# A sparse graph layer on one core: x kept on chip, a reordered end, and selection matrices built by GpSimd during the load

## The diff under test

x is loaded once into `x_all` and kept; before, it was loaded in parts for the transposes and again, at the end of the load, for the residual. The 56 selection matrices of the early visits are built by GpSimd, behind the gathers of their tile, under a semaphore of their own. The four diagonals of the late first visits are built by VectorE. The last tile's row sum is taken in three parts; the late gathers begin with the third segment; the ring of gathered rows has 24 places for 40, the diagonals 12 for 4; normalizations follow their sums two pairs later for five, and VectorE builds 12 late stages ahead for 8.

```diff
-RING = 40
+RING = 24
 S_RING = 20
-DIAGS = 4
+DIAGS = 12
+DIAG_AHEAD = 0
...
-U_AHEAD = 5
-S_AHEAD = 8
+U_AHEAD = 2
+S_AHEAD = 12
...
-    late = first[:2] + [(R, NS - 1) for R in rest] + first[2:] + [(R, NS - 1) for R in full]
+    late = [(R, NS - 1) for R in rest] + first + [(R, NS - 1) for R in full]
...
-    x_early = sb("x_early", [P, 2, BATCH, C])
+    x_all = sb("x_all", [P, TILES, C])
...
-                    if g >= 2:
-                        sp.wait_ge(xT_ps, BATCH // 2 * (g - 1))
                     load_x(g)
-            for part in range(2):
-                sp.wait_ge(sum_ok, TILES - 2 + part)
-                sp.wait_ge(find_ok, TILES - 2 + part)
...
-                    sp.dma_start(x_late(n, m).rearrange("p (t n) -> p t n", n=C),
-                                 x_v[:, ENDS[n]:ENDS[n] + m, :]).then_inc(xl_ld[part], 16)
...
-                if t < TILES:
+                if t == TILES - 1:
+                    act.wait_ge(sum_ok, t)
+                    for s in range(NS):
+                        act.wait_ge(raw_ld[t % RAW][s], 16 * (t // RAW + 1))
+                        first = STARTS[s] + s * K
+                        i = nc.scalar.activation(junk[:, first:first + WIDTHS[s] + K], seg_cols(t, s, K), ACT.Abs,
+                                                 accum_out=parts[:, s:s + 1]).then_inc(parts_ok, 1)
+                    act.wait_ge(parts_ok, NS)
+                elif t < TILES:
...
-            for k in range(PAIRS + U_AHEAD):
-                if k < PAIRS:
-                    sums_out(k)
-                if k >= U_AHEAD:
-                    normal(k - U_AHEAD)
+            turned = 0
+            for k in range(PAIRS):
+                sums_out(k)
+                for _ in range(2):
+                    if GROUPS_END[group_of[turned]][-1] <= k - U_AHEAD:
+                        normal(turned)
+                        turned += 1
+            for k in range(turned, PAIRS):
+                normal(k)
...
-                pe.wait_ge(spread_ok, built_upto[k])
+                if k < N_EARLY:
+                    pe.wait_ge(early_ok, built_upto[k])
+                else:
+                    pe.wait_ge(spread_ok, built_upto[k] - BUILT_EARLY)
...
+            def build_early(k):
+                nonlocal n_early
+                R, segs = stage_segs[k]
+                for s in segs:
+                    if n_early >= S_RING:
+                        pool.wait_ge(y_ps, stage_of[built[n_early - S_RING]] + 1)
+                    nc.gpsimd.tensor_scalar(spread[:, n_early % S_RING, :], lanes32[:, :],
+                                            lane_row[:, R * NS + s:R * NS + s + 1], None,
+                                            ALU.is_equal).then_inc(early_ok, 1)
+                    n_early += 1
...
                 for R, s in GATHERS[t]:
                     gather(R, s)
...
+                if t % 2 == 1 and t < TILES - 1:
+                    roots(t // 2)
+                if t + DIAG_AHEAD < TILES:
+                    for k in range(stages_at[t + DIAG_AHEAD], stages_at[t + DIAG_AHEAD + 1]):
+                        if k in first_no:
+                            make_diag(k)
+                        build_early(k)
...
                 gather(R, s)
-                if n >= 24 and tail_firsts:
-                    make_diag(tail_firsts.pop(0))
+                if n == 1:
+                    roots(PAIRS - 1)
...
-            n_built = 0
+            n_built = BUILT_EARLY
...
-                for _ in visits_of(t - 1):
-                    build(stage)
-                    stage += 1
...
+            for k in firsts[EARLY_DIAGS:]:
+                n, R = first_no[k], stage_segs[k][0]
+                dve.wait_ge(y_ps, firsts[n - DIAGS] + 1)
+                nc.vector.tensor_scalar(diag[:, n % DIAGS, :], ident[:, :], root[:, R:R + 1], None,
+                                        ALU.mult).then_inc(end_diag, 1)
```

More of the change, by code:

```diff
@@ L97, in sparse_path @@
     first_no = {k: n for n, k in enumerate(firsts)}
+    EARLY_DIAGS = sum(k < N_EARLY for k in firsts)
+    stages_at = [0]
+    for now in VISITS:
+        stages_at.append(stages_at[-1] + len(now))
+    BUILT_EARLY = sum(len(segs) for _, segs in stage_segs[:N_EARLY])
     built_upto = [max(built_at[R, s] for s in segs) + 1 for R, segs in stage_segs]
@@ L118, in sparse_path @@
     own_lane = sb("own_lane", [P, 1])
-    half_neg = sb("half_neg", [P, 4])
+    half_neg = sb("half_neg", [P, 8])
     zeros = sb("zeros", [1, C])
@@ L133, in sparse_path @@
     sums = sb("sums", [P, TILES])
+    parts = sb("parts", [P, NS + 1])
     deg = sb("deg", [P, TILES])
@@ L140, in sparse_path @@
     diag = sb("diag", [P, DIAGS, P])
-    HALF_X = TILES // 2
+    assert ENDS == list(range(TILES))
     xT_bank, h_even, h_odd, list_bank, *y_banks = [
@@ L150, in sparse_path @@
     raw_ld = [[sem(f"raw_ld{b}{s}") for s in range(NS)] for b in range(RAW)]
-    x_ld = [sem(f"x_ld{g}") for g in range(2)]
+    x_ld = [sem(f"x_ld{g}") for g in range(BATCHES)]
     w_ld = [sem(f"w_ld{k}") for k in range(2)]
     bias_ld, zero_st = sem("bias_ld"), sem("zero_st")
-    xl_ld = [sem(f"xl_ld{k}") for k in range(2)]
     row_st = [sem(f"row_st{t}") for t in range(TILES // 2)]
@@ L157, in sparse_path @@
     sum_ok, find_ok = sem("sum_ok"), sem("find_ok")
+    parts_ok, two_ok, end_diag = sem("parts_ok"), sem("two_ok"), sem("end_diag")
+    early_ok = sem("early_ok")
     deg_ok, pow_ok = sem("deg_ok"), sem("pow_ok")
@@ L172, in sparse_path @@
     group_of = {k: q for q, ks in enumerate(GROUPS_END) for k in ks}
-    def x_late(n, m=2):
-        b, first = (2, n) if n < HALF_X else (0, n - HALF_X)
-        return raw[:, b, first * C:(first + m) * C]
     def y_pair(k):
@@ L227, in load_x @@
             def load_x(g):
-                sp.dma_start(x_early[:, g % 2], x_v[:, g * BATCH:(g + 1) * BATCH, :]).then_inc(x_ld[g % 2], 16)
+                sp.dma_start(x_all[:, g * BATCH:(g + 1) * BATCH, :], x_v[:, g * BATCH:(g + 1) * BATCH, :]).then_inc(x_ld[g], 16)
             def load_w(s, w):
@@ L250, in _ @@
                 if t % BATCH == 0 and g < BATCHES:
-                    if g >= 2:
-                        sp.wait_ge(xT_ps, BATCH // 2 * (g - 1))
                     load_x(g)
-            for part in range(2):
-                sp.wait_ge(sum_ok, TILES - 2 + part)
-                sp.wait_ge(find_ok, TILES - 2 + part)
[L257 to L261, removed]
-                    sp.dma_start(x_late(n, m).rearrange("p (t n) -> p t n", n=C),
-                                 x_v[:, ENDS[n]:ENDS[n] + m, :]).then_inc(xl_ld[part], 16)
-                    n += m
             out_v = out.rearrange("(m v p) n -> m p v n", v=2, p=P)
@@ L317, in _ @@
             act.wait_ge(find_ok, TILES)
-            act.wait_ge(sum_ok, TILES)
             def sums_out(k):
@@ L342, in turn_x @@
                 g = 2 * m // BATCH
-                pe.wait_ge(x_ld[g % 2], 16 * (g // 2 + 1))
+                pe.wait_ge(x_ld[g], 16)
                 if m >= 1:
@@ L348, in turn_x @@
                         i = nc.tensor.transpose(xT_bank[:, (v * KC + k) * P:(v * KC + k + 1) * P],
-                                                x_early[:, g % 2, 2 * m % BATCH + v, k * P:(k + 1) * P], ident[:, :])
+                                                x_all[:, 2 * m + v, k * P:(k + 1) * P], ident[:, :])
                 i.then_inc(xT_ps, 1)
@@ L397, in add_rows @@
                 if k in first_no:
-                    pe.wait_ge(diag_ok, first_no[k] + 1)
+                    if k < N_EARLY:
+                        pe.wait_ge(diag_ok, first_no[k] + 1)
+                    else:
+                        pe.wait_ge(end_diag, first_no[k] - EARLY_DIAGS + 1)
                     nc.tensor.matmul(y_ps_of(k), diag[:, first_no[k] % DIAGS, :], bias_rows[:, :],
                                      start=False, stop=False, skip_group_check=True)
-                pe.wait_ge(spread_ok, built_upto[k])
+                if k < N_EARLY:
+                    pe.wait_ge(early_ok, built_upto[k])
+                else:
+                    pe.wait_ge(spread_ok, built_upto[k] - BUILT_EARLY)
                 for s in segs:
@@ L491, in make_diag, with degrees @@
                                         ALU.mult).then_inc(diag_ok, 1)
-            seen = 0
+            def degrees(m):
+                both = slice(2 * m, 2 * m + 2)
+                if m < PAIRS - 1:
+                    pool.wait_ge(sum_ok, 2 * m + 2)
+                    nc.gpsimd.tensor_scalar(deg[:, both], sums[:, both], 1.0 - NS * K, None, ALU.add).then_inc(deg_ok, 1)
+                else:
+                    pool.wait_ge(sum_ok, 2 * m + 1)
+                    nc.gpsimd.tensor_scalar(deg[:, 2 * m:2 * m + 1], sums[:, 2 * m:2 * m + 1], 1.0 - NS * K, None, ALU.add)
+                    pool.wait_ge(parts_ok, NS - 1)
+                    nc.gpsimd.tensor_tensor(parts[:, NS:NS + 1], parts[:, 0:1], parts[:, 1:2], ALU.add).then_inc(two_ok, 1)
```

(44 more changed lines are left out.)

## What the kernel has to compute

```python
A = adj + eye(4096)              # adj: 4096 x 4096 f32, about 2 ones per row
deg = A.sum(axis=1)
dinv = rsqrt(deg)
A = A * dinv[:, None] * dinv[None, :]
h = concat([x[:2048] @ weightr, x[2048:] @ weightd])   # x: 4096 x 256 f32
out = leaky_relu(A @ h + bias, 0.01)
y = layernorm(x + out, axis=-1)  # eps 1e-5
```

## Where the time went without the edit

| what | value |
|---|---|
| median of three runs | 302.55 us (301.39 to 306.61) |
| the profiled execution, time / span | 302.2 us / 300.6 us |
| busy: TensorE, VectorE, ScalarE, GpSimd | 178.8, 240.0, 179.3, 149.1 us |
| DMA | 97.36 MB, mean 324 GB/s |
| VectorE, find (L555), 96 | 150.7 us |
| VectorE, selection matrices (L604), 96 | 21.3 us |
| GpSimd, gathers (L480), 96 | 95.8 us |
| GpSimd, diagonals (L490), 32 | 20.4 us |

### Its profile

One profiled execution on the slowest core, in us unless ns is written; L12 is line 12 of the kernel. 1 busy time (PEld: TensorE's weight loads), 2 busy tenths in 40 slices (PEclk: granted clock), 3 DMA queues, 4 the chain that ended last, 5 costly groups with the idle time before them and its releaser, 6 DMA issues.

```text
span 300.6 us, 3083 instructions
## 1 busy us (share of the span) xinstructions
PE 178.8 (59%) x722; PEld 137.6 (46%) x722; DVE 240.0 (80%) x531; ACT 179.3 (60%) x209; POOL 149.1 (50%) x205
## 2 busy tenths in 40 slices
PE   1415516425337995366559949797697876560920
PEld 0313414324226884255438838585465543340810
DVE  1698499899989999969989997999417599699250
ACT  2457876976766868867866686878202345330271
POOL 6010100101276672710837766678877888888210
PEclk9999575577576999769759989789979999976675
DMA  7999999999999999999999999999943356354142
GB/s 230 405 415 425 411 414 423 411 418 412 408 413 414 398 407 413 407 409 419 415 401 410 404 396 410 397 405 361 358 159 104 97 150 181 90 158 119 45 142 99
DMA packets 36459, 97.36 MB, mean 324 GB/s; under 512 B 4052, under 2 KB 21079, under 8 KB 36439
## 3 DMA queue, kind: packets, MB, share of 16 engines
q1 hardware_dynamic: 27222, 80.36, 67.7%
q0 software_dynamic: 4608, 12.59, 13.2%
q10 hardware_dynamic: 4608, 4.20, 4.1%
HBM read 88.74 MB, written 8.39 MB: 323 GB/s over the span
## 4 chain that ended last, share of the span: by engine, by line
DMA 38%; DVE 15%; issue 15%; PE 10%; POOL 10%; ACT 6%; SPq 2%; ACTq 2%; DVEq 0%; POOLq 0%
DMA s_raw<-in_adj_dram 29%; DVE s_found L555 9%; DMA s_ring<-rows,s_lane_idx 6%; POOL s_ring L480 6%; PE s_bank L405 4%; PE s_bank L360 4%; DMA rows<-s_acc 2%; ACT s_junk L302 2%; PE s_bank L396 2%; POOL s_stats L517 2%; SPq L239 2%; ACT s_raw L329 2%; DVE s_spread L604 2%; POOL s_diag L490 1%; ACT s_acc L286 1%
## 5 line engine op out<-in xcount | busy, mean ns | idle before, releaser
L555 DVE FIND_INDEX8 s_found<-s_ones,s_raw 128x8 uint32<-128x1416 f32 (+1 forms) x96 | 150.7, 1582 | 0.0
L302 ACT ACTIVATE s_junk<-s_raw 128x4120 bf16<-128x4120 f32 x32 | 116.5, 3639 | 48.8 <-DMA s_raw<-in_adj_dram 48.8
L480 POOL DMA_INDIRECT s_ring<-rows,s_lane_idx x96 | 95.8, 998 | 29.4 <-issue 21.9
L360 PE MATMUL s_bank<-s_weights,s_x_cols 128*128 128x256 f32 x128 | 50.9, 568 | 64.2 <-ACT s_x_cols L279 41.1
L405 PE MATMUL s_bank<-s_ring,s_spread 128*128 128x256 f32 x192 | 63.7, 426 | 22.1 <-DMA s_ring<-rows,s_lane_idx 21.7
L360 PEld LDWEIGHTS s_bank<-s_weights,s_x_cols 128*128 128x128 f32 x128 | 35.7, 290 | 73.9 <-issue 62.0
L396 PE MATMUL s_bank<-s_acc,s_ident 128*128 128x256 f32 x160 | 53.0, 415 | 6.0 <-ACT s_acc L314 6.0
L405 PEld LDWEIGHTS s_bank<-s_ring,s_spread 128*128 128x128 f32 x192 | 37.4, 209 | 39.2 <-issue 18.6
L499 POOL TENSOR_SCALAR s_deg<-s_sums 128x2 f32<-128x2 f32 x16 | 4.1, 254 | 97.7 <-ACT s_junk L302 97.5
L396 PEld LDWEIGHTS s_bank<-s_acc,s_ident 128*128 128x128 f32 x160 | 32.4, 209 | 11.1 <-ACT s_acc L314 6.5
L324 ACT COPY s_raw<-s_bank 128x512 f32<-128x512 f32 x16 | 9.4, 585 | 40.1 <-PE s_bank L405 40.1
(11 more groups left out here) (62 smaller groups left out, 123.3 us busy)
## 6 DMA issues: line engine op xcount, KB each, us to landing
s_raw<-in_adj_dram SPq DMA_DIRECT2D x64, 704.0 KB, 11.9
s_raw<-in_adj_dram SPq DMA_DIRECT2D x32, 640.0 KB, 9.7
s_x_early<-in_x_dram SPq DMA_DIRECT2D x8, 512.0 KB, 11.0
rows<-s_acc ACTq DMA_DIRECT2D x32, 128.0 KB, 7.0
s_raw<-in_x_dram SPq DMA_DIRECT2D x2, 2048.0 KB, 18.0
out_dram<-s_raw SPq DMA_DIRECT2D x16, 256.0 KB, 2.3
s_ring<-rows,s_lane_idx POOLq DMA_INDIRECT x96, 5.8
s_weights<-in_L_gnn_weightr_dram SPq DMA_DIRECT2D x1, 256.0 KB, 8.4
```

The lines of the kernel that those rows point to most:

```text
L302: nc.scalar.activation(junk[:, :], raw[:, t % RAW, :], ACT.Abs, accum_out=sums[:, t:t + 1]).then_inc(sum_ok, 1)
L360: i = nc.tensor.matmul(h_banks[m % 2][:, v * C:(v + 1) * C], x_cols[:, m % 2, v * KC + k, :], weights[:, side, k, :], start=(k == 0), stop ...
L480: nc.gpsimd.indirect_dma_start(rows, None, tables[s], bass.IndirectOffsetOnAxis(ap=lane_idx[:, R * NS + s:R * NS + s + 1], axis=0)).then_i ...
L555: return nc.vector.max_index(found[:, t // BATCH % 2, t % BATCH, s, :], ones[:, 0:K], seg_cols(t, s, K))
```

## Forecast, written ahead of the run

The prediction took GpSimd's queue, nearly without pause from about tile 22, to set the end. Its sum was 302.5 + 22 (builds) - 4 (slack) - 2.6 (diagonals) - 2 (reload, normalization) = 316 us, stated as 315, range 304 to 322.

## On the chip

New time over old: 1.0592, so slower.

The changed kernel takes 320.74 us (median of 4 runs, 318.93 to 322.48) where the kernel before takes 302.69 us beside it (301.39 to 306.61). The ratio is 1.0592, with a 95% interval of 1.0543 to 1.0641: slower by 18 us. Runs more than 1.5% above the fastest of the same kernel count as slow; the medians here hold all four runs, while the ratios, and the time of the kernel before that stands beside the experiments, leave slow runs out.

The account below looks back on a forecast made before the run.

Parts of the forecast that it names:

- 6.3 us for a tile: GpSimd late in the load: a tile lasts roughly 6.3 us, of which its four gathers take 5.1 us.
- The price of a build: GpSimd: one selection matrix costs about 0.6 us, taken from a 128x128 diagonal at 652 ns.
- The case for the other side: GpSimd builds cost 0.25 us or fit gather gaps; 9 us added, all taken back: 302 us; within 2% had chance 0.20.
- The term for tiles 23 to 31: GpSimd, late load: 36 builds add 22 us to a queue with about 4 us of slack.
- The first 20 builds: The early builds before tile 23: no cost entered the sum, which counted only 36 of the 56 builds.
- second lag: Late GpSimd powers hold up ScalarE and so the loads; claimed to be the same lag, adding nothing.
- What should come back: Savings claimed from moved diagonals, 2.6 us, and from no reload of x with earlier normalization, 2 us.
- the four diagonals: Four late diagonals go from GpSimd to VectorE, giving back 2.6 us at 0.65 us each.
- the missing reload of x and the earlier normalizations: No 4 MB reload from 195.90 us, so faster landings, and earlier normalization at the end: 2 us back together.
- What VectorE gained: VectorE loses the 56 builds, but was said not to set the end there; no time was credited.

## Review

### Why the prediction was right, and where its sum was off

**The main cause.** The kernel became slower because GpSimd, which issues the gathers, got 56 builds of a 128x128 matrix at 615 ns each, and most of them stand where it has hardly a pause. Moving only these builds in the kernel before made it 322.8 us beside 302.85 us; taking only them out of the changed kernel made it 301.8 us. With every matrix that is used built by VectorE and 36 more builds on GpSimd that nobody waits for, it was 318.0 us: GpSimd's time is the cost, not late matrices.

**The direction and the range held.** I forecast 315 us within 304 to 322 us, slower by over 2% with a chance of 0.73; it is 320.7 us. That GpSimd is the bottleneck from about tile 22 on was right: its lag against the kernel before grows from 1.4 us at the degree of tile 23 to 17.1 us at that of tile 31, and the last gather still starts 18.9 us late. One reading under it was off: I took 6.3 us for a tile, but from the degree of tile 23 to that of tile 31 the kernel before needed 7.1 us for each, so a tile had some 0.8 us more than I counted.

**The price of a build was right.** I took 0.6 us from the diagonal of the same shape (652 ns); the build took 615 ns. The case for the other side (the builds are cheap and all is taken back, 302 us) needed 0.25 us for a build or builds that fit into the 0.30 us gaps between gathers; neither came. The Trainium skill, page "GPSIMD Engine Reference", section 4.1 Engine selection, sends elementwise work to VectorE and calls GpSimd about twice as slow for operations with two inputs, but roughly at line rate for one input. This build reads one tensor and one number for each partition, and it took 615 ns on GpSimd and 294 ns on VectorE, 2.1 times as long: here the measurement decides, and at 128 elements in a row one input doesn't make them equal.

**The term for tiles 23 to 31 was about right.** I counted 22 us of builds less 4 us of pauses, so 18 us. Measured with 36 builds that nobody waits for: 21.8 us of builds made the kernel 16.2 us slower, so that 5.6 us were absorbed.

**The first 20 builds were left out of the sum.** I treated tiles 12 to 22 as free, since GpSimd waits 51.2 us for ScalarE between 60 and 212 us. That total hides where the waits stand. In tiles 12 to 14 there are four gathers and four diagonals for each tile, and the degree of tile 15 starts with no wait. With GpSimd building only these 20 matrices, 12.0 us of work, the kernel was 305.6 us, 3.7 us above the one with all builds on VectorE. I had also said that a late GpSimd which holds up ScalarE, and so the loads, adds no second lag. Here it cost time just so: the degree of tile 15 came 5.4 us later, ScalarE waited 4.0 us for the power of these degrees, and the load ended 3.8 us later (start of VectorE's last find), although GpSimd itself had pauses again by tile 27. Together 16.2 + 3.7 = 19.9 us, against the 18 us of my sum; the builds of the changed kernel cost 18.9 us in all (320.7 less 301.8 us), 1 us less than the two parts together, which lies within the spread of the runs.

**What should come back was overestimated.** I gave the four diagonals 2.6 us, and the missing reload of x and the earlier normalizations 2 us. The change without GpSimd's builds gained only 1 to 3 us: 1.0 us by the medians (301.8 beside 302.85 us), 1.0 to 3.3 us by the interval of the ratio (0.9890 to 0.9966). The diagonals did leave GpSimd's queue, but the row sum in three parts and slower powers took most of it back: its last gather began at 277.98 us for 278.39 us. The reload of x was on no wait of GpSimd that counted; GpSimd waited 0.3 us for stored rows after 212 us with it and without it. By the runs the sum is 302.7 + 19.9 less 1 to 3 us, so 320 to 322 us. How the gain divides among the parts wasn't tried.

**What VectorE gained shows in no term.** Its builds fell from 21.3 to 9.9 us of busy time, but the DMA engines were full until about 199 us all the same, and behind that GpSimd's queue set the pace. No run tries VectorE's gain alone.

### What to carry to other kernels

Before work is moved to an engine with a low busy share, look at its queue in the stretch where the work will stand: 50% busy over the span was hardly a pause between tiles 23 and 31, because each gather is 0.95 us busy and 0.30 us of issue that doesn't count as busy. An engine that waits is a free one only in the tiles where the wait stands, so read the waits one by one, not their sum; and an engine that falls behind can hand its lag to the load before it has pauses again. A dummy of the same size that nobody waits for tells the engine's time from the lateness of its results in one run.

### What the runs showed of the hardware that was not expected

- The gap in front of a gather on GpSimd depends on what stands before it: 0.30 us behind another gather, 0.16 to 0.17 us behind a build, a diagonal or a root. The builds got little back by that here: between tiles 23 and 31 each group of them stands behind a root or a diagonal, where the gap was short already, or in front of a degree.
- A lag of GpSimd passed into the load and stayed there: with the 20 early builds GpSimd was 5.4 us late at the degree of tile 15 and ScalarE waited 4.0 us for its power; at the degree of tile 21 only 1.6 us were left, but the load ended 3.8 us late.
